# Two stages of a graph network kernel put into one block and joined by semaphores

**Profile.** One profiled execution on the slowest core, in us unless ns is written; L12 is line 12 of the kernel. 1 busy time (PEld: TensorE's weight loads), 2 busy tenths in 40 slices (PEclk: granted clock), 3 DMA queues, 4 the chain that ended last, 5 costly groups with the idle time before them and its releaser, 6 DMA issues.

```text
span 1698.6 us, 28171 instructions
## 1 busy us (share of the span) xinstructions
PE 1621.6 (95%) x9966; PEld 1499.9 (88%) x9967; DVE 981.5 (58%) x1486; ACT 625.3 (37%) x853; POOL 334.7 (20%) x297
## 2 busy tenths in 40 slices
PE   8988998999999999999689989999999999999997
PEld 5767887899999998998689988899999999999997
DVE  8876884886776677564367565355353442423372
ACT  7105554555565565564233213122231222312230
POOL 1204443563444444342200000000010000000000
PEclk9779999999999999999889999999999999999999
DMA  6306887787997798985352122331222212221101
GB/s 212 113 10 186 249 250 192 211 238 204 273 248 211 209 253 244 284 254 143 68 128 66 33 69 66 95 89 40 56 66 85 65 48 84 67 65 56 56 29 46
DMA packets 96605, 227.53 MB, mean 134 GB/s; under 512 B 11987, under 2 KB 36326, under 8 KB 96524
## 3 DMA queue, kind: packets, MB, share of 16 engines
q1 hardware_dynamic: 70433, 151.67, 28.0%
q0 software_dynamic: 21552, 71.98, 18.9%
q10 hardware_dynamic: 4539, 2.73, 0.6%
HBM read 186.94 MB, written 41.29 MB: 134 GB/s over the span
## 4 chain that ended last, share of the span: by engine, by line
PE 42%; DVE 5%; DMA 2%; ACT 1%; issue 0%; SPq 0%; DVEq 0%
PE layers_ps_o L891 25%; PE layers_ps_g L841 9%; PE layers_ps_g L985 4%; PE layers_ps_g L1017 3%; DMA layers_w_raw<-in_L_gnn_w_rel 1%; DVE layers_w_lo L601 1%; DMA h_rows<-sums 1%; DVE h_lo L643 0%; DVE layers_stats L88 0%; ACT h_hi L488 0%; ACT layers_w_hi L465 0%; DVE x_rows L619 0%; DVE layers_part L688 0%; PE layers_ps_g L863 0%; DMA layers_w_raw<-in_L_gnn_w_root 0%
## 5 line engine op out<-in xcount | busy, mean ns | idle before, releaser
L2527 PE MATMUL l_means_ps<-l_means_w_hi,l_means_g_hi 128*128 128x512 f32 (+1 forms) x912 | 238.9, 343 | 4.7 <-DVE l_means_g_lo L2387 4.7
L2166 ACT CAST l_means_w_hi<-w_raw 128x768 fp32r<-128x768 f32 x204 | 170.0, 837 | 188.3 <-PE l_means_ps L2527 188.0
L891 PE MATMUL layers_ps_o<-layers_w_lo,layers_g_hi 128*125 128x384 f32 (+1 forms) x900 | 237.6, 345 | 0.0
L2527 PE MATMUL l_means_ps<-l_means_w_hi,l_means_g_lo 128*128 128x512 f32 (+1 forms) x912 | 235.8, 340 | 0.0
L2376 DVE TENSOR_TENSOR l_means_w_lo<-w_raw,l_means_w_hi 128x768 fp32r<-128x768 f32 x204 | 186.6, 949 | 85.0 <-ACT l_means_w_hi L2166 84.8
L2527 PE MATMUL l_means_ps<-l_means_w_lo,l_means_g_hi 128*128 128x512 f32 (+1 forms) x912 | 234.9, 339 | 0.0
L891 PE MATMUL layers_ps_o<-layers_w_hi,layers_g_hi 128*125 128x384 f32 (+1 forms) x870 | 229.7, 345 | 0.8 <-DVE layers_w_lo L601 0.7
L891 PE MATMUL layers_ps_o<-layers_w_hi,layers_g_lo 128*125 128x384 f32 (+1 forms) x870 | 228.6, 344 | 0.0
L2511 PE MATMUL l_means_ps<-pick,e_hi 128*128 128x256 f32 (+1 forms) x612 | 167.3, 303 | 14.9 <-issue 14.4
L672 DVE TENSOR_TENSOR h_lo<-layers_ps_o,h_hi 125x768 fp32r<-125x768 f32 (+1 forms) x45 | 45.1, 1002 | 227.8 <-ACT h_hi L499 227.8
L2527 PEld LDWEIGHTS l_means_ps<-l_means_w_hi,l_means_g_hi 128*128 128x128 f32 x912 | 152.7, 189 | 24.0 <-DVE l_means_w_lo L2376 3.6
(11 more groups left out here) (362 smaller groups left out, 2402.5 us busy)
## 6 DMA issues: line engine op xcount, KB each, us to landing
w_raw<-in_L_gnn_W_rel SPq DMA_DIRECT2D x204, 384.0 KB, 6.4
layers_w_raw<-in_L_gnn_w_rel SPq DMA_DIRECT2D x39, 384.0 KB, 7.5
layers_w_raw<-in_L_gnn_w_rel SPq DMA_DIRECT2D x21, 448.0 KB, 8.5
layers_a_raw<-adj SPq DMA_DIRECT2D x9, 769.0 KB
layers_w_raw<-in_L_gnn_W SPq DMA_DIRECT2D x18, 384.0 KB, 3.7
list_now<-targets SPq DMA_DIRECT2D x33, 192.0 KB
layers_w_raw<-in_L_gnn_w_root SPq DMA_DIRECT2D x13, 384.0 KB, 3.4
layers_w_raw<-in_L_gnn_w_root SPq DMA_DIRECT2D x7, 448.0 KB, 4.0
```

What stands on the lines that cost most here:

```text
L891: mm = t.matmul(ps_o[0:NP, i % 2, a_half, 0:half], g, part_of_w[:, a_half * half:(a_half + 1) * half], start=(f == order[0] and n == 0), s ...
L2166: nc.scalar.copy(w_hi[:, f, :], w_raw[:, f, :]).then_inc(w_hi_ready, 1)
L2527: mm = t.matmul(ps_y[j][:, o0:o1], g[:, f, at], w[:, f, o0:o1], start=(f == 0 and opens and g is g_hi and w is w_hi), stop=(f == fc - 1 an ...
```

**Old kernel.**

| what | value |
|---|---|
| median of 3 executions | 1694.28 us (1693.21 to 1700.34) |
| profiled execution | 1700.54 us, span 1698.6 us |
| PE busy | 1621.6 us (95%) |
| DVE busy | 981.5 us (58%) |
| ACT busy | 625.3 us (37%) |
| 826 to 851 us: PE busy, mean granted clock, DMA | 9.85 us, 0.72, 85 GB/s |
| 851 to 877 us: PE busy, mean granted clock, DMA | 21.74 us, 0.81, 179 GB/s |

**Reference program.**

```python
h = jnp.maximum(_layernorm(x, axis=-1), 0.0)
x = x + _L0_gnn_ref(h, edge_index, edge_type_34, ...)   # 34 relations: means per relation @ W_rel, + h @ W_root, then one GCN
h = jnp.maximum(_layernorm(x, axis=-1), 0.0)
x = x + _L1_gnn_ref(h, L1_gnn_W1, L1_gnn_b1, L1_gnn_W2, L1_gnn_b2, edge_index)   # two GCNs
h = jnp.maximum(_layernorm(x, axis=-1), 0.0)
x = x + _L2_gnn_ref(h, node_type_3, ...)                # h joined with a node-type embedding, three RGCNs of 3 relations
h = jnp.maximum(_layernorm(x, axis=-1), 0.0)
x = x + _L3_gnn_ref(h, edge_index, L3_gnn_W, L3_gnn_b)  # one GCN
# GCN: segment_sum((h @ W)[src] * dinv[src] * dinv[dst], dst) + b
```

**Modification.** The units and the layers share one `Block`; semaphores (`units_left`, `all_added`, `counts_stored`) take the place of the barrier between them. The rows are sent by two queues, SyncE's and ScalarE's. The idle products of TensorE at the seam become five of 512 columns in place of twelve and six narrow ones. The table of Sqrt is loaded ahead of the layers. In the second GCN of layer 1 the embedding product stands after two products, not one. In two layers the low parts of a tile are split after the next tile has been taken. The second gather of the units is sent ahead of two indirect additions. Unused semaphores are left out.

```diff
@@ load_rows @@
     @block.sync
     def _(sp):
-        for i in range(1, len(ROW_PARTS)):
+        sp.wait_ge(units_left, 3)
+        sp.wait_ge(all_added, 1)
+        for i in (0, 2):
             fetch_rows(sp, source, h, i, loaded)
...
-        copy_counts(0)
-        act.wait_ge(rows_ready, 1)
-        nc.scalar.copy(chunk(h_hi, 0), chunk(h, 0)).then_inc(hi_ready, 1)
-        for k in range(1, NT):
+        nc.scalar.preload_act_table(ACT.Sqrt)
+        act.wait_ge(units_left, 3)
+        for k in range(NT - 1):
             copy_counts(k)
-        for f in range(1, fc):
+        act.wait_ge(all_added, 1)
+        for i in (1, 3):
+            fetch_rows(nc.scalar, source, h, i, loaded)
+        copy_counts(NT - 1)
+        act.wait_ge(counts_stored, 1)
+        for f in range(fc):
             act.wait_ge(rows_ready, f + 1)
             nc.scalar.copy(chunk(h_hi, f), chunk(h, f)).then_inc(hi_ready, 1)
-        nc.scalar.preload_act_table(ACT.Sqrt)
@@ layers @@
-AWAKE = 6
+AWAKE = 5
...
-                    if i > 0:
+                    if k == NT - 1:
                         lower_parts(layer, i)
...
             take(l0b, k)
+            if k > 2:
+                lower_parts(l0b, k - 2)
             statistics_and_parts(l0b, k, l0b.scale_next)
...
-            if k == 1:
+            if k == 2:
                 typed_rows_low(l21.w[0])
...
+            if k > 2:
+                lower_parts(l23, k - 2)
             statistics_and_parts(l23, k, dinv)
...
+        pe.wait_ge(units_left, 3)
         for i in range(AWAKE):
-            t.matmul(ps_o[:, 0, 0, 0:128], ident[:], ident[:], start=True, stop=True)
+            t.matmul(ps_o[:, 0, 0, :].rearrange("p (a c) -> p a c", c=128), ident[:],
+                     ident[:].unsqueeze(1).broadcast_to([128, 4, 128]), start=True, stop=True)
...
-        gcn_products(l1b, (0,))
+        gcn_products(l1b, range(2))
         pe.wait_ge(emb_ready, 1)
         typed_rows(l21.w[0])
-        gcn_products(l1b, range(1, NT - 1))
+        gcn_products(l1b, range(2, NT - 1))
@@ add_means @@
-        block = ctx.enter_context(nc.Block())
...
             nc.gpsimd.nop().then_inc(index_ready, 1)
+            pool.wait_ge(e_ready, UNIT)
+            gather(1, 2)
             for d in (NT - 2, NT - 1):
...
-            pool.wait_ge(e_ready, UNIT)
-            gather(1, 2)
             pool.wait_ge(e_ready, 2 * UNIT)
...
-            act.wait_ge(all_added, 1)
-            fetch_rows(nc.scalar, sums[0:N, :], second.h, 0, second.rows_loaded)
+            act.wait_ge(y_ready, 2 * last_unit(act) + 4)
+            act.sem_inc(units_left, 1)
...
-            for i in range(LAST_WARM):
-                t.matmul(bank[0:EP, 6, 0:HALF], ones[:], node_iota[0:EP, :], start=True, stop=True, skip_group_check=True)
+            t.matmul(bank[0:EP, 6, 0:HALF], ones[:], node_iota[0:EP, :], start=True, stop=True, skip_group_check=True)\
+                .then_inc(units_left, 1)
@@ gnn_kernel @@
+            block = ctx.enter_context(nc.Block())
             add_means(nc, "l0_means", units, ...
...
-        block = ctx.enter_context(nc.Block())
```

More of the change, by code:

```diff
@@ L114, in fetch_rows, with load_rows @@
         engine.dma_start(h[part, :, at], rows[part, :, at]).then_inc(loaded[i], 16)
-def load_rows(nc, block, sem, source, loaded, h, parts, dinv, adj_all, a, a_parts, a_ready, buffers):
+def load_rows(nc, block, sem, ends, source, loaded, h, parts, dinv, adj_all, a, a_parts, a_ready, buffers):
     fc = ROW_PARTS[-1][-1]
     h_hi, h_lo = parts
+    all_added, units_left, counts_stored = ends
     ones_f, ones, g_hi, g_lo = (buffers[name] for name in ("ones_f", "ones", "g_hi", "g_lo"))
@@ L139, in _ @@
     def _(pool):
+        pool.wait_ge(units_left, 3)
         nc.gpsimd.memset(ones_f[:, 0:128], 1.0)
@@ L237, with layers @@
                           "rows_ready hi_ready rows_split")
-AWAKE = 6
-def layers(nc, block, sem, buffers, loaded, x, h, acc, parts, a, a_parts, a_ready, adj_all, adj, inv_dram, dinv, ident, d, out):
+AWAKE = 5
+def layers(nc, block, sem, ends, buffers, loaded, x, h, acc, parts, a, a_parts, a_ready, adj_all, adj, inv_dram, dinv, ident, d, out):
+    _, units_left, _ = ends
     dim = x.shape[2]
@@ L291, in weights, with named, gcn @@
         return steps[-1]
-    def named(tag, names):
-        return [sem(f"{tag}_{name}") for name in names.split()]
-    def gcn(tag, w, b, slot, scale_next):
+    def named(tag, names, without=""):
+        return [None if name in without.split() else sem(f"{tag}_{name}") for name in names.split()]
+    def gcn(tag, w, b, slot, scale_next, without=""):
         bias_loaded, g_summed, g_hi_ready, g_ready, o_summed, *others = named(
-            tag, "bias_loaded g_summed g_hi_ready g_ready o_summed o_taken inverted rooted rows_ready hi_ready rows_split")
+            tag, "bias_loaded g_summed g_hi_ready g_ready o_summed o_taken inverted rooted rows_ready hi_ready rows_split",
+            without)
         return Gcn(weights(d[w], o_summed, NT), d[b], bias_rows[:, slot], scale_next, bias_loaded, g_summed, g_hi_ready,
@@ L306, in rgcn @@
             tag, "turned g_hi_ready g_ready p_summed y_hi_ready y_ready e_summed e_taken counted counts_taken inv_ready "
-                 "acc_ready o_summed o_taken")
+                 "acc_ready o_summed o_taken",
+            {1: "o_summed o_taken", 2: "turned counted counts_taken inv_ready o_summed o_taken",
+             3: "turned counted counts_taken inv_ready acc_ready"}[number])
         to_rows = slot is not None
@@ L321, in layers @@
     l0b = gcn("l0b", "L0_gnn_W_gcn", "L0_gnn_b_gcn", 0, dinv)
-    l1a = gcn("l1a", "L1_gnn_W1", "L1_gnn_b1", 1, dinv)
-    l1b = gcn("l1b", "L1_gnn_W2", "L1_gnn_b2", 0, None)
+    l1a = gcn("l1a", "L1_gnn_W1", "L1_gnn_b1", 1, dinv, "inverted rooted")
+    l1b = gcn("l1b", "L1_gnn_W2", "L1_gnn_b2", 0, None, "hi_ready rows_split")
     l21 = rgcn(1)
@@ L326, in layers @@
     l23 = rgcn(3, 1)
-    l3 = gcn("l3", "L3_gnn_W", "L3_gnn_b", 0, None)
+    l3 = gcn("l3", "L3_gnn_W", "L3_gnn_b", 0, None, "inverted rooted rows_ready hi_ready rows_split")
     def after(w):
@@ L1830 @@
 LEAD = 6
-LAST_WARM = 12
-Background = namedtuple("Background", "src dst etype kinds adj adj_all ident h node_types emb rows_loaded")
+Background = namedtuple("Background", "src dst etype kinds adj adj_all ident h node_types emb")
 def add_means(nc, tag, units, w_rel, rows, sums, plan, src_index, slot_dst, row_index, row_inv, targets, node_rows, list_rows,
-              list_now, e_raw, w_raw, pick, e_hi, e_lo, root_added, second):
+              list_now, e_raw, w_raw, pick, e_hi, e_lo, root_added, second, block, sem, ends):
     width = rows.shape[1]
@@ L1854, in sb @@
             return ctx.enter_context(nc.sbuf_tensor(f"{tag}_{name}", shape, dt))
-        sem = semaphores(nc, tag, ctx)
+        all_added, units_left, counts_stored = ends
         src_now = sb("src_now", [SLOT, UNIT], I32)
@@ L1955, in add_means @@
         pass_step = sem("pass_step")
-        all_added = sem("all_added")
         def count(eng):
@@ L2067, in _ @@
                 sp.sem_inc(waited, 1)
+            sp.sem_inc(counts_stored, 1)
         @block.gpsimd
@@ L2465, in _ @@
                 dve.sem_inc(waited, 1)
+            dve.sem_inc(units_left, 1)
         @block.tensor
@@ L2586, in gnn_kernel @@
         rows_loaded = [sem(f"rows_loaded{i}") for i in range(len(ROW_PARTS))]
-        root_added = semaphores(nc, "root", ctx)("root_added")
+        means_sem = semaphores(nc, "means", ctx)
+        root_added = means_sem("root_added")
+        ends = [means_sem(name) for name in ("all_added", "units_left", "counts_stored")]
         with ExitStack() as part:
@@ L2608, in gnn_kernel @@
                     e_hi, e_lo, root_added)
+            block = ctx.enter_context(nc.Block())
             add_means(nc, "l0_means", units, d["L0_gnn_W_rel"], rows0, sums0, plan, src_index, slot_dst, row_index,
                       row_inv, targets, node_rows, list_rows, list_now, e_raw, w_raw, pick, e_hi, e_lo, root_added, Background(d["src"], d["dst"], d["edge_type_3"], types2, adj2, adj_all, ident, h,
-                                                   d["node_type_3"], d["L2_gnn_node_emb"], rows_loaded))
+                                                   d["node_type_3"], d["L2_gnn_node_emb"]), block, means_sem, ends)
         parts = [ctx.enter_context(nc.sbuf_tensor(f"h_{part}", [NP, NT, wide], F32R)) for part in ("hi", "lo")]
@@ L2616, in gnn_kernel @@
         buffers = layer_buffers(nc, "layers", ctx, wide, dim, types2)
-        block = ctx.enter_context(nc.Block())
         a_ready = sem("a_ready")
         a_parts = sem("a_parts")
-        loaded = load_rows(nc, block, sem, sums0[0:N, :], rows_loaded, h, parts, dinv, adj_all, a, a_parts, a_ready, buffers)
-        layers(nc, block, sem, buffers, loaded, x, h, acc, parts, a, a_parts, a_ready, adj_all, adj2, inv_dram, dinv, ident, d, out)
```

(2 more changed lines are left out.)

**After the run.** The kernel needs nearly the same time, 0.45% less.

| | before | after |
|---|---|---|
| median of 20 executions each | 1693.2 us (1689.32 to 1703.35) | 1686.61 us (1679.97 to 1697.62) |
| ratio after to before, 95% interval | | 0.9955 (0.9937 to 0.9973) |
| profiled execution, span | 1700.54 us, 1698.6 us | 1683.92 us, 1682.2 us |

The kernel became faster by 6.6 us of 1693; the interval of the ratio allows 4.6 to 10.7 us (0.0027 and 0.0063 of 1693).

A forecast was written before the change was run, and what follows sets the result against it. The prediction took the tensor engine, busy 95% of the span, as the bound, leaving only three seams to gain from: 8 + 3.7 + 1.3 = 13 us, so 1681 us, with 1673 to 1691 as the range.

The forecast's parts named there:

- the seam: Handover from the last relation unit to the first layer: rows, table load and idle products together counted as 8 us gained.
- the embedding product: Second product put into TensorE's 5.35 us weight wait: VectorE's serial work, which leads there, starts 3.7 us sooner.
- the low parts: VectorE's 0.58 us waits for ScalarE, two tiles in two layers: 1.3 of 2.3 us gained, TensorE hides the rest.
- The second gather: Earlier gather in the relation units: moves work off no path that could be seen, counted as nothing.
- a gain that had no figure: Handover to the first layer: wide idle products should spare TensorE's half-rate start, with no size of its own.
- other two terms: Beside the handover's 8 us: embedding product moved into the weight wait, 3.7 us, and split low parts, 1.3 us.
- first rows: Handover: about 3.5 us of landing and 2.5 us of scaling and splitting start TensorE near 845.7, 5.2 us sooner.
- last rows: Handover: 1.92 MB at 179 GB/s puts them near 852, 6 to 7 us sooner, though weights share the engines.
- table load: Handover: the Sqrt table load, 1.28 us on the chain of waits, moves into idle time.
- The wide idle products: Handover: should spare TensorE's half-rate start, no figure; their five multiplications were also named as a risk of delaying the first chunk.

**Why the prediction was right in its side and off in its terms.**

The time forecast was 1681 us with 1673 to 1691, and 1686.61 was measured: the side is right, and the gain is 6.6 us where 13 were forecast. It is 0.45% (0.27 to 0.63), just short of the 0.5% for which a chance of 0.70 was given. The seam came near its forecast partly by luck, as rows that gained less than was counted were made up for by a gain that had no figure; of the other two terms one came to half and one had the wrong sign.

**The main cause is the seam.** The eight copies of the rows no longer stand behind the end of a block. Measured from the end of the units to the first product of the layers, the seam took 48.0 to 49.6 us in three profiles of the kernel before and 42.1 to 43.2 us in four with the shared block and two queues, 6.1 us less on the mean (48.9 and 42.8). With the second gather, the embedding product and the low parts put back it still took 43.2 us; that kernel's time, 1691.97 against 1694.16 us (ratio 0.9948 to 1.0011), is too scattered to show it, so the cause rests on the stages of the traces.

The forecast for the seam was 8 us, from first rows that start the first sum 5.2 us sooner, last rows that come 6 to 7 us sooner, and a table load of 1.28 us that leaves the chain; the half rate of the tensor engine at its start was to be spared too, without a figure. Both gains of the rows were over-sized. The first part was to be taken 3.5 us after it was sent; with all copies sent at once it was taken 6.6 us after, and the first sum started 2.0 us sooner, on the mean of the profiles 1.9 us. The last rows were taken 29.1 to 30.2 us after the units, against 31.2 to 32.9 before, 2.3 us sooner on the mean. They were forecast from their bytes alone. In all four profiles VectorE waits last for the third of six pieces, takes it 24.7 to 25.7 us after the units, and then takes one piece every 1.5 us: the last rows stand behind VectorE's own work. The table load left the chain as forecast. With it and the rows, the fourth of six sums, which needs the last rows and the first weight, starts 4.2 us sooner (33.9 us after the units on the mean, not 38.0).

The rest of the gain, 1.9 us, is half rate that went at another place than forecast, behind the start of the fourth sum. Before, the tensor engine ran dry for 3.3 to 4.3 us ahead of that sum and ran at half rate for a time behind it, so that the 60 matmuls from there to the first product took 10.4 to 11.2 us. With the shared block and two queues it waits less than 0.8 us there, the half rate stays away, and they take 8.8 to 8.9 us. Sending all rows by one queue in order shows what that is worth: the first part was taken 15.6 us after the units, 3.5 us sooner than in the changed kernel, and the fourth sum began 0.3 us sooner, but ahead of it the engine had run dry for 3.84 us, the 60 matmuls took 11.6 us, and the seam, 44.5 us, was 2.4 us longer (1.3 us longer than the longest of the four).

The Trainium skill's page "DMA: Bandwidth & Descriptors" says, in "Issuing engines are not separate DMA queues", that copies started by different engines run on the same 16 DMA engines, and that starting them from several saves only the time of issuing. The trace agrees: two queues put the first part 3.5 us later than one, not sooner.

**The wide idle products.** They were to spare the half rate at the first sum. In the changed kernel they didn't: a pair took 0.73 us for some 3 us, and with ten products in place of five, and a gap of 1.83 us in place of 4.68, it was the same. Nor does the half rate go with the old products: with five wide products and the rows by one queue it wasn't there, and in one of three profiles of the kernel before it wasn't either. It set little here, as the changed kernel still waits 0.75 us ahead of the fourth sum. No gain of this part is shown.

**The embedding product.** It was put behind two products of its GCN in place of one, into the tensor engine's wait for its weight. The forecast was 3.7 us, from VectorE's wait of 3.76 us for the second product. The term was over-sized. The stretch of the embedding took 86.2 to 87.5 us in four profiles with the old order (mean 87.0) and 84.2 to 85.7 us in three with the new one (mean 85.2), 1.8 us less. VectorE did take the second product 3.8 us sooner, counted from the GCN's first product (18.1 us in place of 21.9). The step that failed is that this would last through VectorE's serial work: the third product needs a bank that VectorE frees only behind the late weight and 4.42 us of bias, so the old wait of 5.35 us came back as one of 2.98 us, with half rate behind it, and VectorE waited 2.16 us for that product; the third was taken 2.8 us sooner and the fourth 1.7. With the bias put ahead of the weight the tensor engine's wait and the half rate were gone, VectorE waited 0.73 us, and the stretch took 79.4 us, 6.3 us less than in the changed kernel (the whole kernel 1680.49 us).

**The low parts.** 1.3 us were forecast as a gain; they are a loss. The first layer took 50.56 to 50.58 us in four profiles with the new order and 50.08 to 50.11 us in four with the old one, 0.48 us more. The two waits of VectorE for ScalarE, 0.58 us each, went, as forecast, but VectorE then waits 0.60 us for the tensor engine, which is busy with its products there, and the tensor engine waits 0.43 us for a low part that comes later. In the other layer that was changed so the stretch took 21.33 to 22.85 us, and 21.43 to 21.95 with the old order, 0.4 us more on the mean, with too much scatter to call it shown.

**The second gather.** The second gather of the units, sent ahead of two additions, was counted as nothing. The second unit ended 18.4 us after the first in the four profiles with the gather moved, and 20.2 to 21.1 us in four without it, so about 2 us were gained there; over the whole of the units, profiles with the same code differ by 4.6 us (682.0 and 686.5), and the gain isn't resolved in that.

The means give 6.1 + 1.8 - 0.5 - 0.4 = 7.0 us, the last of them not shown, beside 6.6 us measured. That the profiled executions before and after differ by 16.6 us is no measure of the change: a stall of 6 us in one relation unit, and 2 us of half rate behind it, stand in two of three profiles of the kernel before and not in the third.

**What to carry to other kernels.**

When a barrier between two stages goes, count what then competes: rows that were sent one part after the other now go out together, and here the first piece was taken no sooner and the last 2.3 us sooner. Ask also what a gap costs behind its end: with the gap ahead of them the same 60 matmuls took up to 2.7 us longer, at half rate. Before work is moved into a gap of one engine, ask what the other engine must have done for the work behind it, and move that too; here one swapped line took 6.3 us off its stage, as much as the seam gave. Before two traces are compared as totals, compare them stage by stage, and take a second trace of the kernel before.

**What was not expected of the hardware.**

The tensor engine stood for 6.0 and 7.7 us in the middle of a loop over units, with two or three packets of the instruction queue (0.03 and 0.05 MB) around that time, in two profiles of a kernel whose third profile has none of it. The Trainium skill's page "Runtime: NRT & Kernel Launch" says in "Instruction fetch mechanics" that an engine's instructions are refilled in blocks of 16 KiB, and that a taken branch to a target outside of what is held must wait for its load. The trace agrees as far as it goes: 0.98 MB in 60 packets is 16 KB a packet, the two profiles with the stall have four packets more than the third (60 and 56), and the stall stands ahead of the eighth unit, by the program the second pass of a loop, behind that loop's first jump back. That the engine waited for these packets is argued from this, not shown. Why it comes in one execution and not in another, no run here shows.

With ten wide idle products the granted clock fell after the first sum had begun, though they had ended 1.83 us ahead of it: a pair took 0.46 us at first and 0.73 us from 1.4 us on, where the granted clock was 0.50 for 3 us. With five, ended 3.04 us ahead, it stayed at 1.00 in the kernel that sends its rows by one queue.
